# Two recurrences with the hidden state as the stationary operand, gates in column halves, and a second feed-forward in blocks of 256 tokens

### Which function is being tuned?

```python
def cell(h, x):
    gi = x @ W_ih + b_ih
    gh = h @ W_hh + b_hh
    i_r, i_z, i_n = jnp.split(gi, 3, axis=-1)
    h_r, h_z, h_n = jnp.split(gh, 3, axis=-1)
    r = jax.nn.sigmoid(i_r + h_r)
    z = jax.nn.sigmoid(i_z + h_z)
    n = jnp.tanh(i_n + r * h_n)
    h_new = (1.0 - z) * n + z * h
    return (h_new, h_new)
...
# layer 0: weights rounded to three values, activations to 8 bits, F = 1024
h = bitlinear(x, w_gate_up)
a, b = jnp.split(h, 2, axis=-1)
return bitlinear(jax.nn.silu(a) * b, w_down)
...
# layer 1: weights through a 16-level code (NF4), F = 704
a = jnp.einsum('bsd,fd->bsf', x, w1)
b = jnp.einsum('bsd,fd->bsf', x, w2)
return jnp.einsum('bsf,df->bsd', jax.nn.silu(a) * b, w3)
...
x = x + ffn0(gru0(cond_2048, x))
x = x + ffn1(gru1(cond_2048, x))
x = x + moe2(mix2(x))
x = x + moe3(attention3(x))
```

### Which lines change?

- **Recurrence.** The state (128 features x 64 sequences) becomes the stationary operand, and columns of the weights move. Each gate's 256 columns are cut in halves of 128; the first half goes to PSUM partitions 0 to 63 and the second to 64 to 127, so that sequences times halves fill 128 partitions. The reset gate and the state part of the new gate go out in one matmul of 256 moving columns, the update gate in one of 128.
- **Inputs.** The projection stage is gone: each step multiplies its 64 tokens with `W_ih` itself, after a matmul that puts the biases there (three bf16 parts of each, made in the setup by VectorE).
- **Turning back.** The new state comes out with sequences on partitions; TensorE transposes it, and ScalarE copies it to where the next step reads it. VectorE forms `z*h + n*(1-z)`, with `1-z` from a second sigmoid.
- **Staircases.** The first layer's moves from VectorE to GpSimd, beside the recurrence and in fp32; the second layer's two stay on VectorE, in the stage that transposes the weights.
- **Second feed-forward.** Blocks of 256 tokens (four steps) in place of 128. State and hidden values are split into a high and a low part (`fp32r`, single-pass matmuls); GpSimd splits the hidden ones. Three items (a chunk up or a chunk down) follow each step.
- **Loads.** The second layer's `W_ih` and `W_hh` load during the first layer. The weights of the third layer's experts (`load_w2`) load in the mixing stage behind the second layer in place of during it. Loops of the first layer are written out.

```diff
-def gru_inputs(nc, m, layer, xT, ld, ld_count, beside_dve, beside_sync):
...
-        for to, g0, summed in ((R, 0, s.r_mm), (Nn, 4, s.n_mm), (Z, 2, s.z_mm)):
-            for g in range(2):
-                for k in range(KD):
-                    last = nc.tensor.matmul(to[:, g * B:(g + 1) * B], m.whh[:, k, (g0 + g) * P:(g0 + g + 1) * P],
-                                            h[:, k, :], start=False, stop=g == 1 and k == KD - 1)
-            last.then_inc(summed, 1)
...
+    def pe_fill(eng, step):
+
+        wait(eng, s.n_summed, done + step)
+        for c0 in range(KD):
+            nc.tensor.matmul(A[half(c0), 0:3 * P], m.ones16[0:3, 0:B], bias[:, c0, 0:3, :], start=True, stop=False)
+        for k in range(KD):
+            for c0 in range(KD):
+                nc.tensor.matmul(A[half(c0), 0:2 * P], xT[:, k, step * B:(step + 1) * B], wih[:, k, c0, 0:3:2, :],
+                                 start=False, stop=False)
+        wait(eng, s.z_sig, done + step)
+        for c0 in range(KD):
+            nc.tensor.matmul(Z[half(c0), 0:P], m.ones16[0:3, 0:B], bias[:, c0, 3, :], start=True, stop=False)
+        for k in range(KD):
+            for c0 in range(KD):
+                nc.tensor.matmul(Z[half(c0), 0:P], xT[:, k, step * B:(step + 1) * B], wih[:, k, c0, 1, :],
+                                 start=False, stop=False)
+
+    def pe_turn(eng, step):
+
+        eng.wait_ge(s.h_rows, done + step + 1)
+        nc.tensor.transpose(TURN[:, 0:P], rows, m.ident).then_inc(s.h_turned, 1)
+
+    def pe_step(eng, step):
+
+        if step:
+            pe_turn(eng, step - 1)
+            eng.wait_ge(s.h_ready, done + step)
+            h = slot(step - 1)
+        else:
+            h = m.condT
+        to = A[:, 0:3 * P].rearrange("p (g n) -> p g n", g=3)
+        for k in range(KD):
+            for c0 in range(KD):
+                last = nc.tensor.matmul(to[half(c0), 0:3:2, :], h[:, k, :], whh[:, k, c0, 0:3:2, :],
+                                        start=False, stop=k == KD - 1)
+        last.then_inc(s.a_mm, 1)
+        for k in range(KD):
+            for c0 in range(KD):
+                last = nc.tensor.matmul(Z[half(c0), 0:P], h[:, k, :], whh[:, k, c0, 1, :], start=False, stop=k == KD - 1)
+        last.then_inc(s.z_mm, 1)
+
+    def act_turned(eng, step):
+        eng.wait_ge(s.h_turned, done + step + 1)
+        nc.scalar.activation(slot(step), TURN[:, 0:P].rearrange("p (k b) -> p k b", k=KD), ACT.Copy).then_inc(s.h_ready, 1)
...
+    def dve(eng, step):
+        before = rows if step else m.cond_tok
+        eng.wait_ge(s.r_sig, done + step + 1)
+        nc.vector.tensor_tensor(t, A[:, HN_AT], r, ALU.mult).then_inc(s.n_gated, 1)
+        eng.wait_ge(s.n_gated, done + step + 1)
+        nc.vector.tensor_tensor(t, t, A[:, IN_AT], ALU.add).then_inc(s.n_summed, 1)
+        eng.wait_ge(s.z_sig, done + step + 1)
+        nc.vector.tensor_tensor(zh, z, before, ALU.mult).then_inc(s.z_times, 1)
+        eng.wait_ge(s.n_tanh, done + step + 1)
+        nc.vector.tensor_tensor(e, n, zc, ALU.mult).then_inc(s.n_times, 1)
...
+        nc.vector.tensor_tensor(rows, zh, e, ALU.add).then_inc(s.h_rows, 1)
...
 def phase_layer0
         if works(g):
-            gru.pe(pe, g * 2, 2 * p)
+            gru.pe_fill(pe, g * 2)
+            gru.pe_step(pe, g * 2)
...
+        @block.gpsimd
+        def _(pool):
+            nf4_sums(nc, m, pool, 2)
...
+def nf4_sums(nc, m, pool, j):
...
+    v.memset(total, values[0]).then_inc(added, 1)
+    for i in range(1, len(values)):
+        pool.wait_ge(added, i)
+        v.tensor_scalar(step, n.scaled[j], least[i], values[i] - values[i - 1], ALU.is_ge, ALU.mult).then_inc(lvl, 1)
+        pool.wait_ge(lvl, i)
+        v.tensor_tensor(total, total, step, ALU.add).then_inc(added, 1)
...
 def phase_layer1
+    STEPS = 4
+    W = STEPS * B
+    CHUNKS = T // STEPS * F1C
...
+    def pe_up(pe, i):
+        b, a = i // F1C, i % F1C
+        pe.wait_ge(s.h_low, (b + 1) * STEPS)
+        wait(pe, s.hid, i - 2)
+        at = F1 - P if a == F1C - 1 else a * P
+        for j in range(2):
             for k in range(KD):
+                for part in (h_high, h_low):
+                    last = nc.tensor.matmul(GU[i % 3][:, j * W:(j + 1) * W], m.w1T[j][:, k, at:at + P], part[b % 2][:, k, :],
+                                            start=k == 0 and part is h_high, stop=k == KD - 1 and part is h_low)
+        last.then_inc(s.up, 1)
+
+    def pe_down(pe, i):
+        b, a = i // F1C, i % F1C
+        if a == 0:
+            wait(pe, s.out, b - 1)
+        for j, split in enumerate((s.high, s.low)):
+            pe.wait_ge(split, i + 1)
+            for g in range(KD):
+                last = nc.tensor.matmul(X[b % 2][:, g * W:(g + 1) * W], m.w3T[:, a, g * P:(g + 1) * P], piece[(2 * i + j) % 3],
+                                        start=a == 0 and j == 0 and g == 0, stop=a == F1C - 1 and j == 1 and g == KD - 1)
             last.then_inc(s.down, 1)
...
+            for t in range(LAST + 1):
+                if t < T:
+                    gru.pe_fill(pe, t)
+                    gru.pe_step(pe, t)
+                elif t == T:
+                    gru.pe_turn(pe, T - 1)
+                for i in items(t):
+                    if i % 2 == 0 and i // 2 < CHUNKS:
+                        pe_up(pe, i // 2)
+                    elif i % 2 == 1 and i // 2 >= LAG:
+                        pe_down(pe, i // 2 - LAG)
...
-        gru_inputs(nc, m, 0, m.xb, m.ld_gru0, 32, lambda dve: nf4_staircase(nc, m, dve, (2,)),
-                   lambda sp: nf4_w3_by_rows(nc, m, sp))
...
-        gru_inputs(nc, m, 1, m.xa, m.ld_gru1, 32, lambda dve: nf4_staircase(nc, m, dve, (0, 1)), lambda sp: None)
...
-        phase_layer1(nc, m, m.xa, m.xb, lambda sp: (load_mix2(nc, m, w, sp), load_w2(nc, m, w, sp)))
+        phase_layer1(nc, m, m.xa, m.xb, lambda sp: load_mix2(nc, m, w, sp))
...
-        phase_mix2(nc, m, m.xb, m.xa, load_ada)
+        phase_mix2(nc, m, m.xb, m.xa, lambda sp: (load_ada(sp), load_w2(nc, m, w, sp)))
```

More of the change, by code:

```diff
@@ L53 @@
 ADA_W = ZONE + 14000
-MIX2 = ARENA - 1100
+MIX2 = TAIL_AT - 1100
 WL3 = ZONE + 5144
@@ L125, in phase_setup @@
     c = carver(m.arena, ZONE)
-    m.giT = c(G3, N)
+    m.gate_bias = [c(KD, 4, P, dtype=BF16, parts=3) for _ in range(2)]
+    m.after_bias = c.place[0]
     m.xtok = c(NSUB, D)
-    m.wih = c(KD, 3 * D)
-    m.whh = c(KD, 3 * D)
+    m.wih = [c(KD, 3 * D)]
+    m.whh = [c(KD, 3 * D)]
     m.x1_rows = [c(D) for _ in range(2)]
@@ L135, in phase_setup @@
     x0T = m.x0T
-    t = carver(m.arena, ZONE)
-    wg = t(2 * F0 // P, D)
+    u = carver(m.arena, m.zone_after_setup)
+    wg = u(2 * F0 // P, D)
+    wgq = u(2 * F0 // P, D, dtype=BF16)
+    wdq = u(KD, F0, dtype=BF16)
+    t = carver(m.arena, m.nf4.end)
     wd = t(KD, F0)
-    wgq = t(2 * F0 // P, D, dtype=BF16)
-    wdq = t(KD, F0, dtype=BF16)
+    assert t.place[0] <= ZONE
     rounded = carver(m.arena, XA)(2 * F0 // P * D)
-    u = carver(m.arena, m.zone_after_setup)
+    t = carver(m.arena, m.nf4.level_at)
+    b_ih, b_hh = ([t(3 * D, parts=3) for _ in range(2)] for _ in range(2))
+    b_full = t(KD, 4, P, parts=3)
+    spare = m.ada.rearrange("p a b -> p (a b)")[0:3, :]
+    b_high = spare[:, 0:KD * 2 * P].bitcast(BF16).rearrange("p (c g n) -> p c g n", c=KD, g=4)
+    b_mask = spare[:, KD * 2 * P:KD * 2 * P + 2]
+    assert t.place[0] <= m.nf4.level_end
     cond = u(D, parts=B)
@@ L265, in _ @@
         def _(dve):
+            dve.wait_ge(ident_done, 1)
+            nc.vector.tensor_scalar(b_mask[:, 0:1], m.ident[0:3, 0:1], 1.0, None, ALU.subtract).then_inc(gb, 1)
+            nc.vector.tensor_scalar(b_mask[:, 1:2], m.ident[0:3, 2:3], -1.0, None, ALU.mult).then_inc(gb, 1)
+            dve.wait_ge(ld_gb, 64)
+            count = 2
+            for j in range(2):
+                gates = lambda v: v.rearrange("p (g c n) -> p c g n", g=3, c=KD)
+                ih, hh = gates(b_ih[j]), gates(b_hh[j])
+                nc.vector.tensor_tensor(b_full[:, :, 0, :], ih[:, :, 0, :], hh[:, :, 0, :], ALU.add).then_inc(gb, 1)
+                nc.vector.tensor_copy(b_full[:, :, 1, :], ih[:, :, 2, :]).then_inc(gb, 1)
+                nc.vector.tensor_copy(b_full[:, :, 2, :], hh[:, :, 2, :]).then_inc(gb, 1)
+                nc.vector.tensor_tensor(b_full[:, :, 3, :], ih[:, :, 1, :], hh[:, :, 1, :], ALU.add).then_inc(gb, 1)
+                count += 4
+                for i in range(2):
+                    dve.wait_ge(gb, count)
+                    nc.vector.tensor_copy(b_high, b_full).then_inc(gb, 1)
+                    dve.wait_ge(gb, count + 1)
+                    nc.vector.scalar_tensor_tensor(b_full, b_high, b_mask[:, i:i + 1], b_full, ALU.mult, ALU.add).then_inc(gb, 1)
+                    count += 2
+                dve.wait_ge(gb, count)
+                nc.vector.tensor_copy(m.gate_bias[j], b_full).then_inc(m.gate_bias_ready, 1)
+                dve.wait_ge(m.gate_bias_ready, j + 1)
             for j in range(0, 8, 2):
```

(183 more changed lines are left out.)

169 lines of the change are left out of this document (61 added, 108 removed).

### Where does the old version spend its time?

One profiled execution on the slowest core, in us unless ns is written; L12 is line 12 of the kernel. 1 busy time (PEld: TensorE's weight loads), 2 busy tenths in 40 slices (PEclk: granted clock), 3 DMA queues, 4 the chain that ended last, 5 costly groups with the idle time before them and its releaser, 6 DMA issues. The chain is left out here.

```text
span 2259.3 us, 31026 instructions
## 1 busy us (share of the span) xinstructions
PE 1923.2 (85%) x10684; PEld 1523.4 (67%) x10700; DVE 1234.2 (55%) x2664; ACT 696.2 (31%) x1624; POOL 66.6 (3%) x84
## 2 busy tenths in 40 slices
PE   1999967999957899899779999999979943999992
PEld 1487734999935678778467777777744433999991
DVE  5678878333346667667676666666653231333332
ACT  1334432111111444444344333334323211323320
POOL 0000000000000000000000000000000013000005
PEclk6899978899976999999989999999999965999996
DMA  5000001300000512112400000000024012111113
GB/s 143 13 1 0 0 28 46 105 0 0 0 28 0 177 35 64 35 46 56 128 1 1 1 1 1 0 0 0 1 107 154 0 64 97 33 34 35 33 31 117
DMA packets 64637, 91.36 MB, mean 40 GB/s; under 512 B 4790, under 2 KB 43708, under 8 KB 64287
## 3 DMA queue, kind: packets, MB, share of 16 engines
q1 hardware_dynamic: 61138, 81.83, 11.9%
q0 software_dynamic: 3072, 8.39, 1.2%
q10 hardware_dynamic: 348, 0.15, 0.0%
HBM read 73.34 MB, written 17.02 MB: 40 GB/s over the span
## 5 line engine op out<-in xcount | busy, mean ns | idle before, releaser
L1037 PE MATMUL bank<-tail_parts 128*128 128x512 f32 x2592 | 620.8, 398 | 49.4 <-DVE tail_parts L1444 17.2
L1037 PEld LDWEIGHTS bank<-tail_parts 128*128 128x128 f32 x2592 | 486.8, 191 | 161.0 <-issue 46.8
L1028 ACT ACTIVATE tail_parts<-arena 128x512 fp32r<-128x512 f32 (+1 forms) x241 | 125.3, 554 | 177.3 <-DVE arena L1459 138.5
L2304 ACT ACTIVATE arena<-bank,arena 128x128 f32<-128x128 f32 x312 | 89.0, 368 | 211.1 <-PE bank L2278 108.3
L2278 PE MATMUL bank<-arena,tail_experts 128*128 128x128 f32 x1248 | 146.8, 276 | 0.0
L2278 PEld LDWEIGHTS bank<-arena,tail_experts 128*128 128x128 f32 x1248 | 143.7, 193 | 0.1
L1661 PE MATMUL bank<-arena 128*128 128x512 f32 x256 | 124.6, 613 | 8.6 <-DVE arena L1804 8.6
L1733 ACT ACTIVATE arena<-bank 32x128 f32<-32x128 f32 x256 | 68.6, 268 | 179.2 <-PE bank L1685 174.5
L2328 DVE COPY tail_experts<-arena 128x2048 f32 x39 | 47.9, 1227 | 108.6 <-PE bank L2278 108.6
L382 PE MATMUL bank<-arena 128*128 128x64 f32 x792 | 96.4, 280 | 6.3 <-DVE arena L408 6.3
L382 PEld LDWEIGHTS bank<-arena 128*128 128x128 f32 x792 | 93.5, 196 | 9.9 <-DVE arena L408 9.9
(11 more groups left out here) (326 smaller groups left out, 2845.4 us busy)
## 6 DMA issues: line engine op xcount, KB each, us to landing
arena<-router_weights SPq DMA_DIRECT2D x32, 512.0 KB, 4.9
arena<-in_L_ffn_W_dram SPq DMA_DIRECT2D x16, 512.0 KB, 10.9
arena<-in_L_ffn_W_dram SPq DMA_DIRECT2D x8, 1024.0 KB, 12.9
arena<-in_L_cond_qkv_w_dram SPq DMA_DIRECT2D x1, 6144.0 KB, 24.3
slot_inputs<-arena SPq DMA_DIRECT2D x2, 2496.0 KB, 18.3
arena<-slot_inputs SPq DMA_DIRECT2D x39, 128.0 KB, 2.0
slot_outputs<-arena SPq DMA_DIRECT2D x39, 128.0 KB, 1.7
arena<-in_x_dram SPq DMA_DIRECT2D x2, 1024.0 KB, 10.1
```

Of the source, the lines that this page charges most:

```text
L1028: return nc.scalar.activation(high, x, ACT.Copy) if by_act else nc.vector.tensor_copy(high, x)
L1037: last = nc.tensor.matmul(to, w(a, k), x(b, k), start=start and k == 0 and i == 0, stop=stop and k == chunks - 1 and i == 2)
L2304: nc.scalar.activation(to[:, a, :], of[:, a * P:(a + 1) * P], ACT.Gelu, bias=m.biasB[:, bass.ds(e * HC + (at + a), 1)]).then_inc(out, 1)
```

### How long did it take before?

| | |
|---|---|
| median of 3 runs | 2266.23 us (2264.59 to 2266.37) |
| profiled execution, its own time | 2261.0 us |
| profiled execution, span | 2259.3 us |
| mean granted TensorE clock | 0.917 of full speed |
| TensorE matmul busy (PE) | 1923.2 us, 85% |
| weight load busy (PEld, overlaps PE) | 1523.4 us, 67% |
| VectorE busy (DVE) | 1234.2 us, 55% |
| ScalarE busy (ACT) | 696.2 us, 31% |
| GpSimd busy (POOL) | 66.6 us, 3% |

### What did the forecast say?

The prediction took TensorE to bound both recurrent stages. Its terms, -43 - 5 - 29 + 12 + 10 = -55 us, gave about 2210 us, range 2165 to 2350.

### Faster or slower?

New time over old: 1.0104, so slower.

The changed kernel takes 2288.22 us (median of 4 runs, 2286.72 to 2293.7) against 2266.05 us before: a ratio of 1.0104, 95% interval 1.0086 to 1.0121. It is about 22 us slower, where 55 us less had been forecast. The profiled execution's span went from 2259.3 to 2284.7 us.

A forecast was written before the change was run, and what follows sets the result against it.

The forecast's parts named there:

- GpSimd's staircase beside VectorE, the bias preparation and the later weight load may cost 10 together: First layer's moved staircase, setup biases and late load: together up to 10 us added to the kernel.
- the overlap of the column halves: Recurrent steps: both halves' passes run side by side, 2.8 us a step instead of 5.6; assumed, shown by no row.
- the named way to a slower kernel: Halves run one after another: each of 64 steps costs 2.8 us more, kernel about 2390 us; slower 0.32.
- the rest of the sum: The other terms of the forecast: -43, -5, -29 and +12 us.
- Projection stage: First layer's projection stage removed: half of 87.0 us, so 43 us less.
- Stage between the layers: Only the 6.7 us from the staircase's end to the first step can shrink, by about 5 us.
- First layer without GpSimd's staircase: First layer's recurrence: a round costs 12.3 us against 11.56, 12 us more in all.
- Second layer: Second layer's rounds fall from 14.74 to 12.0 us: 44 us less over 16, about 29 after a longer drain.
- a longer drain: Behind the second layer's rounds: cuts their 44 us gain to about 29.
- a step was priced at 3.9 us: One recurrent step: 2.8 us of overlapped passes plus 1.1 for biases, transpose and the wait for its copy.
- the 4.5 of the sum: First-layer round: 4.5 us of other work beside 7.8 us for its two steps.

### Why was the prediction wrong?

The main cause of the measured 22 us: the first layer's staircase on GpSimd. With it given back to VectorE, which then runs it alone for 29 us, the kernel took 2224.2 us in place of 2288.2. So on GpSimd it costs 64 + 29 = 93 us. The traces give the same: from the first layer's first transpose to its last it was 274.0 us with the staircase on GpSimd and 180.8 us with it on VectorE.

- **The failed step: "GpSimd's staircase beside VectorE, the bias preparation and the later weight load may cost 10 together".** This term was mis-sized: the staircase alone cost 93 us. GpSimd's compares and adds over whole rows are 7.2 and 4.5 us long and read SBUF. Of VectorE's three instructions of the step with both inputs in SBUF, two went from 0.29 to about 3.0 us each on average while it ran; one of them makes the next state. A step took 11.9 us on average in place of 6.1, over the 15 steps that fall into those 185 us. The forecast priced the meeting as a slight slowing, with no row for the 10 us and without the length of a GpSimd instruction. The other two parts of the term were small: the setup with the bias preparation ended at 67 us (66 before), and from the end of the second layer to the end of the kernel, where the later weight load falls, it is 1622.2 us (1624.0 before; 1625 to 1628 in the kernels of the experiments).
- **Which meeting counts** was shown by two runs. With GpSimd busy as long with memsets alone (the staircase left out), those VectorE instructions took 288 to 293 ns and the kernel 2204.2 us. With the same staircase in instructions an eighth as long they took 381 to 447 ns and the kernel 2220.8 us. The memsets are 1.9 us long and the short reading instructions 0.8 and 1.1 us, so it is the reading that counts and not the length alone. The Trainium skill's page "SBUF — State Buffer" (Who interferes with whom) says that a VectorE instruction with two SBUF inputs contends with a GpSimd instruction that reads SBUF and not with one that only writes. The traces agree: 2941 and 3105 ns beside reading instructions, 288 and 293 beside memsets. The same page of the Trainium skill (Summary: rules for kernel authors) says that the second of the two to issue blocks until the first finishes. The traces agree for the adds (VectorE went on 0.15 us behind the end of one) and not for the compares: there the two-input instruction was let go 4.8 us into an instruction of 7.2.
- **The lower clock is a follower.** The granted clock was 0.74 of full speed in the stretch with GpSimd busy and 0.95 in the first layer once the staircase was back on VectorE: TensorE sat idle for VectorE (4.5 us before the transpose at 97.31 us), and then ran its first passes behind most of the waits at the lower of its two levels (eight passes 1.97 us at a granted clock of 0.50, against 1.08).
- **Right: the overlap of the column halves,** which had been the main doubt and the named way to a slower kernel. Eight passes of 256 columns take 1.08 us; with both halves forced through the same columns they take 1.94, the step 8.68 us in place of 6.10, and the kernel 2384.0 us in place of 2224.2. The case that came out slower was another than the one that was named.
- **Right in its numbers, partly by luck: the rest of the sum.** Projection stage: forecast -43, measured -44 us. Stage between the layers: -5 and -5. First layer without GpSimd's staircase: forecast +12, measured +9 us (217 against 208). Second layer: forecast -29, measured -30 us. Two errors cancel in the second layer: the forecast took 44 us off for the rounds and gave 15 back for a longer drain, but the recurrence became 31.5 us shorter (200.7 against 232.2) and the drain behind it 1 us longer. One reason is that a step was priced at 3.9 us, by TensorE's work and the wait for the transposed state. Ahead of any feed-forward work the second layer's first steps take 4.86 us; TensorE also waits 0.59 us there for the gates on ScalarE and VectorE, which the sum hadn't counted. So a round takes 13.1 us and not 12.0. In the first layer the round came out as forecast (12.3, measured 12.25 us), though two such bare steps leave 2.5 us of it to the feed-forward and not the 4.5 of the sum. Without the 10 us of the failed term the forecast sum is 2201 us; the run in which GpSimd only wrote took 2204.2.
- **Where the expected gain went:** 79 us of it were there (44 + 5 + 30), and the first layer gave back 106. The change was two moves in one; the rewritten recurrence and the GpSimd staircase have opposite signs, and the second one hides the first.

### What carries over to other kernels?

Before work is moved to an idle GpSimd, list its instructions' lengths and whether they read SBUF, and look on the other side for VectorE instructions with two SBUF inputs on the critical chain: each may wait for most or all of a GpSimd instruction (here up to 4.5 us). Short GpSimd instructions, an operand in PSUM on VectorE's side, or another engine for the work avoid it; here cutting the instructions in eight was worth 67 us, and moving them back to VectorE 64. Cutting made GpSimd's own work longer, 235 us in place of 185, so look also for what waits for its end. With a small stationary operand, writing two products to the two halves of the PSUM partitions lets TensorE run them side by side; here that is worth 160 us.

### What did the runs show of the hardware that was not expected?

- The two halves' passes overlap even when all four passes of one half stand ahead of the other's in the kernel's order: eight passes took 1.09 us in that order and 1.08 by turns, and 1.94 through one half.
- GpSimd instructions that only write still hold up some VectorE instructions: `tensor_scalar` from fp32 to bf16, all in SBUF, went from 683 to 1291 ns and from 294 to 1050 ns, while `tensor_tensor` with two SBUF inputs stayed at 288 to 293 ns.
- One GpSimd instruction lets go of different VectorE instructions at different times: beside a compare of 7.21 us from 92.49 on, `tensor_tensor` with two SBUF inputs was let go at 97.25, 2.4 us before its end, and `tensor_scalar` from fp32 to bf16 at 99.84, 0.14 us behind its end. Why is not shown.
- Cutting has a price of its own: in eighths VectorE lost 0.09 to 0.15 us an instruction, and GpSimd's pieces summed to 8.7 and 6.1 us in place of 7.25 and 4.5. Eight adds took 5.48 us even with VectorE idle, so most of that is not waiting.
